# Reordering VectorE's work and folding the first layer's biases into a row of the weights

## The chip, the cores and the metric

The kernel runs on one core of one Trainium2 chip. The metric is the device time of one execution in microseconds (us); less is better. The core has five engines that run their own instruction streams and wait for each other through semaphores: TensorE (PE in the profile, with its weight loads as PEld), VectorE (DVE), ScalarE (ACT), GpSimd (POOL) and SyncE (SP). TensorE, ScalarE and VectorE share the accumulator memory PSUM, here 8 banks of 512 float32 columns; the rest lives in SBUF.

## The reference, cut to what matters

For 64 images: 36 patch tokens from a small convolution-like projection are normalised and joined with 128 text tokens, which gives 164 tokens of 128 features. Then come one attention layer with rotary positions and biases, and one transformer layer with attention and a mixture of experts (64 experts, two per token, a capacity per expert).

```python
h = tokens(x) ; h = concatenate([h, txt], axis=1)            # (64, 164, 128)
h = h + attn(layernorm(h), Wqkv, bqkv, Wproj, bproj)         # 8 heads of 16, rotary, biases
h = h + ffn(layernorm(h), ...)                               # second layer:
  x1 = layernorm(x, ln1); x = x + attention(x1) @ wo         #   attention without rotary and biases
  x2 = layernorm(x, ln2)
  gate_v, gate_i = top_k(softmax(x2 @ wr), 2)                #   two experts per token
  pos = cumulative count of the expert's earlier choices; keep = pos < C
  x + sum over the two choices of  gate * keep * expert(x2)  #   w1, gelu, w2
```

The layer normalisation in front of the first attention has no gain and no shift, so the 128 values of a normalised row add up to zero.

## The kernel before, in words

After a first stage (patches to tokens, tables, buffers filled with zeros) comes the main loop over the images, two at a time (p = 0 and 1, each with its own set of buffers and its own four PSUM banks). Each image goes through attention twice (a = 0 the first layer, a = 1 the second). A third stage runs the experts block by block, and a last one adds the experts' results to the residual.

Every engine's stream in the main loop is written out by hand in `half(light, heavy)`: the *light* part of one image (normalise, turn, project, the row maxima of the scores) is interleaved with the *heavy* part of the other (scores, exponentials, weighted sums, denominators). A pair of images is four halves, in this text half 1 to half 4:

```python
def pair(n, more=True):
    half((1, 0, n), (0, 0, n))            # half 1: light is image 1, first layer
    half((0, 1, n), (1, 0, n))            # half 2: light is image 0, second layer
    half((1, 1, n), (0, 1, n))            # half 3: light is image 1, second layer
    half((0, 0, n + 1), (1, 1, n), more)  # half 4: light is image 0 of the next pair
```

In a half with light layer 0 (halves 1 and 4), VectorE adds the residual of the image before (`add_residual`, xm, L1172), takes its statistics, and in `rotate` makes the rotary form of queries and keys: products of the projections in PSUM with cosines (rt, L1268), an addition of a table of biases (`ropeb`, L1274), products of the partners with sines (L1268), the sum as bfloat16 (qkb, L1276), and the values with their bias (va, L1277). TensorE's `max_scores` (L601) waits for qkb (first group) and for va (second group); it stands in TensorE's stream behind the other image's scores (L561). In half 4 VectorE first looks at the next image (statistics) and normalises it (`normalize_image`, L1161), which waits for GpSimd's power (rs, L965); GpSimd does that after `scatter`, four indirect DMAs (slots_x, L1010) that it starts in halves 2 and 3.

In a half with light layer 1 (halves 2 and 3), VectorE adds the residual (h, L1172), takes statistics, waits for GpSimd's two steps (ve and rs, L972 and L975), normalises (xh, L1161), and goes on with `read_counts`, `find_slots` and the choice weights (L1210 to L1241) of the image before. `top_two` (L1189 to L1204: the two best experts, their indices, one-hot rows oh and their sum ohs) stands at the end of the half before. TensorE turns xh (L548), projects (L571, L574) once ScalarE has copied the turned rows (xhT, L815), and runs `counts` (L653 to L657: how often each expert was chosen) between the score groups (1,0) and (1,1) of L561. `counts` writes PSUM bank 1, so `project` of the second layer waits for `read_counts`. TensorE's `idle_products` (L627) compute nothing that is used. ScalarE computes the exponentials of the scores (L807) and, per image, one small exponential of the difference of the two best logits (e, L876) as soon as VectorE has it.

A half ends with qm (L1321), the scores' queries with the maxima added, from which the next half's scores start, and then with the denominators, and oT (L1284), which `out_project` (L634) needs.

## Time and profile before

| what | value |
|---|---|
| median of 3 runs | 2880.99 us (2873.3 to 2888.45) |
| the profiled execution | 2873.76 us, its span 2871.9 us |
| busy, share of the span | PE 80%, PEld 65%, DVE 64%, POOL 52%, ACT 37% |
| mean granted TensorE clock | 0.923 of 2.4 GHz |
| instructions | 66295 |

The first 180 us are the first stage, the main loop runs to about 2122 us, and the experts and the last stage take the rest. A busy TensorE is not TensorE at its peak, since ends of pipelined matmuls are modelled. The granted clock is the share of 2.4 GHz that TensorE was given; it is 1.0 or 0.5 in every stretch of the record.

How to read the views that the rows come from: a row of the timeline has start and duration in us, engine, line, operation, written tile <- read tiles, shapes and count, and in brackets the idle time of the engine just before it with what ended that idle time. A group by line has, behind the count, its busy us and the mean ns of one, then the idle time before it. A stretch has start:end, its length, the busy us of PE, PEld, DVE, ACT and POOL with the count of instructions, the granted clock, the DMA engines' busy share and GB/s. A DMA issue has the KB of one and the median us from issue to landing.

### The profile page before, as it was taken

Reading aid. Unit: us, or ns where it says so; the run is one execution under the profiler, and the core shown is the slowest. Engines: PE = TensorE matmul, PEld = TensorE weight load, DVE = VectorE, ACT = ScalarE, POOL = GpSimd, SP = SyncE. Lnnn points to the kernel's source line nnn. Section 1 sums busy time; section 2 is a strip of 40 time slices with the busy share of each in tenths; the row PEclk is TensorE's granted clock in tenths of the full one; section 3 lists DMA queues with packets and bytes.
Section 4 is the critical chain, followed back from the end, with each engine's and each line's share of the span. In section 5 each row is a group of like instructions: output and inputs, shape, how many; then the busy total and the mean of one; then the engine's idle time right before and its main releaser. Section 6 shows DMA issues by size and latency. Waiting matters only on the chain.

```text
span 2871.9 us, 66295 instructions
## 1 busy us (share of the span) xinstructions
PE 2287.6 (80%) x19725; PEld 1869.2 (65%) x19726; DVE 1832.1 (64%) x5459; ACT 1064.3 (37%) x2544; POOL 1496.6 (52%) x1834
## 2 busy tenths in 40 slices
PE   3648899888888898888898889888866777777750
PEld 3436677766667776767676677766755777777750
DVE  3347777777777777777777777777763334444448
ACT  0014344344334434344444444443333444444430
POOL 0224655555555555565656655555554445555540
PEclk9769999999999989999999999999988999999985
DMA  7870000000000000000000000000014444411126
GB/s 184 192 140 12 19 12 12 12 12 12 17 11 11 12 12 13 13 9 9 10 10 14 8 9 9 9 10 12 8 40 119 141 139 130 123 53 27 25 49 194
DMA packets 182118, 133.01 MB, mean 46 GB/s; under 512 B 43036, under 2 KB 161385, under 8 KB 182088
## 3 DMA queue, kind: packets, MB, share of 16 engines
q10 hardware_dynamic: 89760, 62.00, 9.2%
q1 hardware_dynamic: 55752, 58.56, 6.7%
q0 software_dynamic: 36576, 12.07, 2.2%
q8 instruction: 16, 0.26, 0.0%
q14 instruction: 14, 0.11, 0.0%
HBM read 78.98 MB, written 68.51 MB: 51 GB/s over the span
## 4 chain that ended last, share of the span: by engine, by line
PE 38%; DVE 21%; issue 15%; POOL 9%; DVEq 6%; ACT 5%; SPq 3%; DMA 2%; ACTq 1%; POOLq 0%
PE ps L561 7%; PE ps L759 5%; PE ps L620 5%; PE ps L766 4%; DVE rt L1268 4%; PE ps L571 4%; POOL slots_x L1010 3%; PE ps L627 3%; PE ps L601 3%; DVEq L1407 2%; POOL rs L965 2%; DVE qkb L1276 2%; DVE stat L1150 2%; ACT big L807 2%; PE ps L634 2%
## 5 line engine op out<-in xcount | busy, mean ns | idle before, releaser
L561 PE MATMUL ps<-qm,keys 128*82 128x164 f32 x4096 | 672.8, 315 | 25.9 <-DVE qm L1321 24.4
L807 ACT ACTIVATE big<-ps 82x656 f32<-82x656 f32 x512 | 362.9, 709 | 738.4 <-PE ps L561 738.4
L561 PEld LDWEIGHTS ps<-qm,keys 128*82 128x82 f32 x4096 | 579.8, 158 | 85.8 <-issue 57.5
L1180 DVE TENSOR_REDUCE mx<-ps 82x4 f32<-82x656 f32 x512 | 413.6, 835 | 163.3 <-PE ps L601 152.4
L1010 POOL DMA_INDIRECT slots_x<-x,scu x256 | 366.7, 1433 | 110.8 <-issue 110.8
L905 ACT ACTIVATE big<-ps,b1c 128x128 f32<-128x128 f32 x912 | 262.2, 368 | 347.9 <-PE ps L759 347.1
L1060 POOL DMA_INDIRECT choice_y<-big,eu x228 | 239.8, 1052 | 288.7 <-DVE big L1403 133.6
L759 PE MATMUL ps<-big,keys 128*128 128x128 f32 x1824 | 257.6, 286 | 140.8 <-DVE big L1396 137.7
L759 PEld LDWEIGHTS ps<-big,keys 128*128 128x128 f32 x1824 | 227.9, 197 | 158.1 <-issue 154.5
L1029 POOL TENSOR_TENSOR qk<-rt 128x656 f32<-128x656 f32 x64 | 143.6, 2244 | 338.8 <-DVE rt L1268 338.8
L1393 DVE COPY keys<-spare 128x512 f32 x228 | 142.7, 626 | 205.7 <-issue 132.6
L627 PE MATMUL ps<-zeros,ident 128*128 128x512 bf16 x703 | 260.6, 434 | 0.0
L829 ACT ACTIVATE keys<-qk 32x328 f32<-32x328 f32 x512 | 241.8, 472 | 14.3 <-POOL qk L1029 8.2
L766 PE MATMUL ps<-spare,big 128*128 x1824 | 246.3, 279 | 0.0
L601 PE MATMUL ps<-qkb 16*82 16x164 bf16 x2048 | 167.3, 255 | 88.6 <-ACT va L853 43.5
L766 PEld LDWEIGHTS ps<-spare,big 128*128 128x128 f32 x1824 | 225.9, 195 | 1.6 <-issue 0.7
L601 PEld LDWEIGHTS ps<-qkb 16*82 16x82 bf16 x2048 | 80.2, 115 | 214.0 <-ACT qkb L848 55.6
L571 PE MATMUL ps<-xhT,wqk 128*128 128x164 f32 x1024 | 178.6, 318 | 45.8 <-ACT xhT L815 37.0
L620 PE MATMUL ps<-big,va 82*32 82x164 f32 x4096 | 178.4, 317 | 24.7 <-ACT big L807 24.6
L571 PEld LDWEIGHTS ps<-xhT,wqk 128*128 128x128 f32 x1024 | 147.1, 192 | 62.7 <-ACT xhT L815 47.3
L620 PEld LDWEIGHTS ps<-big,va 82*32 82x32 f32 x4096 | 123.9, 113 | 54.2 <-ACT big L807 36.6
L972 POOL TENSOR_SCALAR ve<-mv 82x2 f32<-82x2 f32 x64 | 11.9, 185 | 266.1 <-DVE mv L1155 266.1
(175 smaller groups left out, 3671.6 us busy)
## 6 DMA issues: line engine op xcount, KB each, us to landing
spare<-in_w SPq DMA_DIRECT2D x128, 256.0 KB
slots_x<-zeros ACTq DMA_DIRECT2D x4, 5289.0 KB, 55.2
big<-slots_x ACTq DMA_DIRECT2D x228, 64.5 KB
choice_y<-zeros ACTq DMA_DIRECT2D x32, 328.0 KB
store<-in_x SPq DMA_DIRECT2D x64, 108.0 KB
big<-choice_y ACTq DMA_DIRECT2D x16, 320.0 KB
spare<-choice_y ACTq DMA_DIRECT2D x16, 320.0 KB
slots_x<-x,scu POOLq DMA_INDIRECT x256, 4.0
```

The lines of the kernel that those rows point to most:

```text
L561: ins = pe.matmul(bank(p, j, HALF, g * N, (g + 1) * N), keys[p][:, j, g, s * HALF:(s + 1) * HALF], qm[p][:, g, :], start=True, stop=True)
L571: pe.matmul(bank(p, g // 2, 128, (g % 2) * N, (g % 2 + 1) * N), (wqk0 if a == 0 else wqk1)[:, g, :], xhT[p][:, :], start=True, stop=True)
L601: ins = pe.matmul(bank(p, j, HALF, g * N, (g + 1) * N), qkb[p][r:r + HD, g, s * HALF:(s + 1) * HALF], qkb[p][r:r + HD, 2 + g, :], start=Tr ...
L620: ins = pe.matmul(ps[32 * j:32 * j + 32, 4 * p, g * N:(g + 1) * N], va[p][:, s, 4 * g + j, :], pT[p][:, s, 2 * j + g, :], start=(s == 0), ...
L627: pe.matmul(bank(p, 3, 128, 0, 512), ident[:, :].bitcast(BF16)[:, 0:128], zeros[:, :].bitcast(BF16)[:, 0:512], start=True, stop=True)
L759: pe.matmul(ps[:, 2 + f, 0:128], w1c[p % 2][:, f * 128:(f + 1) * 128], eT[p % 2][:, :], start=True, stop=True).then_inc(h_ps, 1)
L766: ins = pe.matmul(ps[:, 6 + p % 2, 0:128], hT[p % 2][:, f, :], wring[:, bass.ds(b, 1), F + f * H:F + (f + 1) * H].rearrange("p o h -> p (o ...
L807: act.activation(pT[p][:, s, 4 * half:4 * half + 4, :].rearrange("p (b g) n -> p b (g n)", b=2), R[p][0:HALF, 2 * half:2 * half + 2, 0:2 * ...
L829: ins = act.activation(keys[p][32 * j:32 * j + 32, j, :, :], qk[p][32 * j:32 * j + 32, 2:4, :], ACT.Identity)
L905: act.activation(hT[p % 2][:, f, :], ps[:, 2 + f, 0:128], ACT.Gelu_apprx_tanh, bias=b1c[:, bass.ds(look[0], 1), f]).then_inc(gelu_done, 1)
L1010: pool.indirect_dma_start(slots_x[0:SLOTS, :], bass.IndirectOffsetOnAxis(ap=scu[p][:, t, k:k + 1], axis=0), x2[p][:, t, k, :], None, bound ...
L1180: dve.tensor_reduce(mx[p][:, s, :].rearrange("p (g j r) -> p j g r", g=2, j=4)[:, b:b + 2, :, HD], R[p][0:HALF, b:b + 2, 0:2 * N].rearrang ...
```

## The change

1. The biases of the first layer's queries, keys and values: the last of the 128 rows of the first layer's weights is subtracted from the other 127 (normalised rows add up to zero, so the last feature is minus the sum of the others), and the biases are put in its place. ScalarE copies the first 127 rows of the turned tile into a tile of its own, imT, whose row 127 is one. `rotate` loses its addition of `ropeb`, the tables for it are not made, and the values are copied by ScalarE (`copy_values`), between two of its exponentials, in place of VectorE.
2. `top_two` is cut in two. Its first part (best two, indices, difference) goes behind the statistics of the second layer's light half, ahead of xh; the second (`one_hot`) goes behind xh.
3. `counts` goes behind the turn of xh in TensorE's stream, ahead of `project`, and into bank 2; its wait on `read_counts` goes from `project` to `max_scores`.
4. The choice weights (exponential, sum, reciprocal, products) are made once for all images ahead of the last stage, from a tile that holds all differences; `find_slots` keeps its four steps for the slots.
5. `normalize_image` goes behind the first two maxima of its half. In half 3, `read_counts` goes behind the look at the next image, and on GpSimd `deviations(1)` goes ahead of `deviations(0)`.
6. Two more DMAs at the start: the last weight row is broadcast to 127 partitions, for queries and keys (127 x 1024 float32) and for values (127 x 128); the tables bqk0 and bv0 go.

```diff
@@ tables and first stage
-            (trif[:, :], tri), (ropet[:, :, :], rope), (bqk0[:, :], b_qk0),
-            (wqk0[:, :, :], w_qk0), (wv0[:, :], w_v0), (bv0[:, :], b_v0.broadcast_to([HALF, H])), (wo0[:, :, :], w_o0),
+            (trif[:, :], tri), (ropet[:, :, :], rope),
+            (wqk0[0:H - 1, :, :], w_qk0[0:H - 1]), (wqk0[H - 1:H, :, :], b_qk0),
+            (lastqk, w_qk0[H - 1:H].broadcast_to([H - 1, 8, H])), (wv0[0:H - 1, :], w_v0[0:H - 1]),
+            (wv0[H - 1:H, :], b_v0), (lastv, w_v0[H - 1:H].broadcast_to([H - 1, H])), (wo0[:, :, :], w_o0),
...
-            for g in range(4):
-                dve.tensor_scalar(ropeb[:, g, :], ropet[:, g, :], bqk0[:, g:g + 1], None, ALU.mult)
...
+            dve.tensor_tensor(wqk0[0:H - 1, :, :], wqk0[0:H - 1, :, :], lastqk, ALU.subtract)
+            dve.tensor_tensor(wv0[0:H - 1, :], wv0[0:H - 1, :], lastv, ALU.subtract).then_inc(tables_step, 1)
@@ TensorE
             def project(p, a, n):
                 pe.wait_ge(xT_ready[p], c2(n, a))
-                if not first(n) and a == 1:
-                    pe.wait_ge(cnt_read[p], c1(n - 1))
...
             def max_scores(p, a, n, s, i):
...
                     pe.wait_ge(qkb_ready[p], c2(n, a))
+                    if a == 1 and not first(n):
+                        pe.wait_ge(cnt_read[p], c1(n - 1))
...
                         scores(hp, ha, hn, 1, 0)
-                    if not first(lnum):
-                        counts(lp, lnum - 1)
-                    if heavy:
                         scores(hp, ha, hn, 1, 1)
                     pe.wait_ge(xh_ready[lp], c2(lnum, 1))
                     turn(lp, 0, xh[lp], xT_ps[lp])
+                    if not first(lnum):
+                        counts(lp, lnum - 1)
                     project(lp, 1, lnum)
@@ ScalarE
                     exponentials(hp, ha, hn, 0, 1)
+                if la == 0 and more:
+                    act.wait_ge(rope_step[lp], lnum * 2 + 1)
+                    copy_values(lp, v_ready0)
+                if heavy:
                     exponentials(hp, ha, hn, 1, 0)
...
                     copy_logits(hp, hn - 1)
-                    act.wait_ge(idx_ready[hp], c1(hn - 1))
-                    act.activation(e2[hp][:, :], dif[hp][:, :], ACT.Exp).then_inc(e2_ready[hp], 1)
@@ GpSimd
                 if la == 1:
                     deviations_twice(lp, lnum)
+                if la == 1:
+                    deviations(1, lp, lnum)
                 if next_image:
                     deviations(0, heavy[0], heavy[2] + 1)
                 if la == 1:
-                    deviations(1, lp, lnum)
                     normalize(1, lp, lnum, h1, xin, xin_ready)
@@ VectorE
                 dve.wait_ge(slot_step[p], n * 4 + 4)
...
-                dve.wait_ge(e2_ready[p], c1(n))
-                dve.tensor_scalar(gt[p][:, :, 1], e2[p][:, :], 1.0, None, ALU.add).then_inc(slot_step[p], 1)
...
+            def choice_weights():
+                both = gate[:, :].rearrange("p (c k) -> p c k", k=2)
+                dve.wait_ge(weight_step, 1)
+                dve.tensor_scalar(weight[1], weight[0], 1.0, None, ALU.add).then_inc(weight_step, 1)
...
                                       ).then_inc(rope_step[p], 1)
-                    if m == 0:
-                        dve.wait_ge(rope_step[p], n * 3 + 1)
-                        dve.tensor_tensor(rt[p][:, 0:4, :], rt[p][:, 0:4, :], ropeb[:, :, :], ALU.add).then_inc(rope_step[p], 1)
...
-                dve.tensor_tensor(va[p][:, :, :, 0:HD],
...
                     add_residual(lp, 0, lnum)
                     statistics(1, lp, lnum, h1)
+                    if not first(lnum):
+                        top_two(lp, lnum - 1)
                     normalize(1, lp, lnum, h1, 1, xh, xh_ready)
                     if not first(lnum):
-                        read_counts(lp, lnum - 1)
+                        one_hot(lp, lnum - 1)
                     if next_image:
                         look_at_image(heavy[0], heavy[2] + 1)
                     if not first(lnum):
+                        read_counts(lp, lnum - 1)
                         find_slots(lp, lnum - 1)
-                    if next_image:
-                        normalize_image(heavy[0], heavy[2] + 1)
                 else:
                     if next_image:
                         look_at_image(heavy[0], heavy[2] + 1)
-                        normalize_image(heavy[0], heavy[2] + 1)
...
-                if more:
-                    for s in range(2):
+                for s in range(2):
+                    if more:
                         for i in range(2):
                             maxima(lp, la, lnum, s, i)
+                    if s == 0 and next_image:
+                        normalize_image(heavy[0], heavy[2] + 1)
...
-                if heavy and heavy[1] == 0 and not first(heavy[2]):
-                    top_two(heavy[0], heavy[2] - 1)
...
-            for p in range(2):
-                dve.wait_ge(gate_done[p], B // 2)
+            choice_weights()
```

## Rows read from the trace of the kernel before

**Rows 1.** The tile qm: its instruction (min/median/max ns, first and last start).
```profile
L1321 DVE TENSOR_TENSOR qm<-qk,ps x128: 495/497/498, 186.5 to 2122.0; 128x328 f32<-128x328 f32 x128
```
**Rows 2.** Stretches in us: the loop, then two pairs of it.
```profile
186.50:2122.00 1935.50, 1720.06 (x15342) 1345.16 (x15342) 1408.99 (x4012) 784.05 (x1585) 1110.68 (x1315) 0.95 0.05 12
1349.70:1409.00 59.30, 51.76 (x485) 40.64 (x484) 44.59 (x129) 24.68 (x50) 35.56 (x43) 1.00 0.05 10
1164.80:1226.80 62.00, 55.54 (x485) 43.78 (x484) 44.76 (x128) 24.77 (x50) 34.15 (x40) 0.92 0.05 10
```
**Rows 3.** Timeline of half 1 of the pair at 1349.70 us.
```profile
1351.65 1.04 PE L634 MATMUL ps<-wo,oT 128*82 128x128 f32 x8
...
1355.33 0.84 DVE L1274 TENSOR_TENSOR rt<-rt,ropeb 128x656 f32<-128x656 f32 x1
1355.37 2.39 PE L561 MATMUL ps<-qm,keys 128*82 128x164 f32 x16
...
1356.96 0.84 DVE L1276 TENSOR_TENSOR qkb<-rt 128x656 bf16<-128x656 f32 x1
...
1357.80 0.71 ACT L807 ACTIVATE big<-ps 82x656 f32<-82x656 f32 x1 [0.40 <-PE ps L561]
1357.86 0.15 PEld L601 LDWEIGHTS ps<-qkb 16*82 16x82 bf16 x4 [0.38 <-DVE qkb L1276]
...
1358.19 0.15 PEld L601 LDWEIGHTS ps<-qkb 16*82 16x82 bf16 x4 [0.18 <-DVE va L1277]
```
**Rows 4.** Groups by line: ScalarE's copy of the second layer's values.
```profile
L853 ACT ACTIVATE va<-ps 82x256 f32<-82x256 f32 x64 | 24.4, 381 | 0.0
```
**Rows 5.** Timeline of half 4 of the same pair.
```profile
1396.58 1.40 POOL L1010 DMA_INDIRECT slots_x<-x,scu  x1 [0.30 <-issue]
...
1396.86 1.04 PE L634 MATMUL ps<-wo,oT 128*82 128x128 f32 x8
...
1399.10 0.60 DVE L1161 TENSOR_SCALAR xh<-hin,mv,rs 82x128 f32<-82x128 f32 x2 [1.77 <-POOL rs L965]
1399.62 0.41 DVE L1172 TENSOR_TENSOR xm<-ps,xin 82x256 f32<-82x256 f32 x1
...
1404.25 0.15 PEld L601 LDWEIGHTS ps<-qkb 16*82 16x82 bf16 x4 [0.84 <-DVE qkb L1276]
```
**Rows 6.** Timeline of the start of half 2 of the same pair.
```profile
1364.47 0.34 DVE L1189 MAX8 v<-lg 82x8 f32<-82x64 f32 x2
1364.61 1.10 PE L634 MATMUL ps<-wo,oT 128*82 128x128 f32 x8
...
1365.54 0.17 DVE L1197 CAST ix<-i 82x4 f32<-82x4 uint32 x1
...
1366.34 0.41 DVE L1172 TENSOR_TENSOR h<-ps,hin 82x256 f32<-82x256 f32 x1
...
1367.96 1.32 PE L561 MATMUL ps<-qm,keys 128*82 128x164 f32 x8
...
1368.88 0.59 DVE L1161 TENSOR_SCALAR xh<-h,mv,rs 82x128 f32<-82x128 f32 x2 [1.22 <-POOL rs L975]
...
1369.53 0.36 PE L548 MATMUL ps<-ident,xh 82*128 82x82 f32 x2 [0.25 <-DVE xh L1161]
...
1370.47 1.38 PE L571 MATMUL ps<-xhT,wqk 128*128 128x164 f32 x8 [0.58 <-ACT xhT L815]
```
**Rows 7.** Groups by line: two additions of GpSimd.
```profile
L1029 POOL TENSOR_TENSOR qk<-rt 128x656 f32<-128x656 f32 x64 | 143.6, 2244 | 338.8 <-DVE rt L1268 338.8
...
L1001 POOL TENSOR_TENSOR x<-xh,be2r 82x512 f32<-82x512 f32 x64 | 80.8, 1263 | 0.0
```
**Rows 8.** Timeline: ScalarE's entry into the loop; VectorE's into the last stage.
```profile
174.89 0.31 ACT L813 ACTIVATE xhT<-ps 128x164 f32<-128x164 f32 x1 [33.09 <-issue]
...
2792.97 1.14 DVE L1422 SCALAR_TENSOR_TENSOR big<-big,gate,store 82x128 f32<-82x128 f32 x4 [11.38 <-DMA big<-choice_y]
```
**Rows 9.** DMA issues: the zeros of the first stage.
```profile
slots_x<-zeros ACTq DMA_DIRECT2D x4, 5289.0 KB, 55.2
```

More of the change, by code:

```diff
@@ L119, in program @@
         rs = [two(f"rs{l}", [HALF, 2, 2]) for l in ln]
+        imT = two("imT", [128, N])
         xhT = two("xhT", [128, N])
@@ L150, in program @@
         i8 = two("i8", [HALF, 2, 8], U32)
-        dif = two("dif", [HALF, 2])
-        e2 = two("e2", [HALF, 2])
+        dif = sb("dif", [HALF, 2 * B])
         ix = two("ix", [HALF, 2, 2])
@@ L159, in program @@
         pos = two("pos", [HALF, 2, 2])
-        keep = two("keep", [HALF, 2, 2])
         mnp = two("mnp", [HALF, 2, 2])
@@ L164, in program @@
         off = two("off", [HALF, 2, 2])
-        gt = two("gt", [HALF, 2, 2])
         store = sb("store", [128, 2 * B * H])
@@ L170, in program @@
         gate = sb("gate", [HALF, 2 * B * 2])
+        weight = [t[:, :, :].rearrange("p t e -> p (t e)") for t in before]
         with ExitStack() as early:
@@ L825, in copy_logits, with copy_values @@
                                ACT.Identity).then_inc(lg_ready[p], 1)
+            def copy_values(p, done):
+                act.activation(va[p][:, :, :, 0:HD],
+                               ps[0:HALF, 4 * p:4 * p + 2, 2 * N:2 * N + H].rearrange("p t (h d) -> p t h d", d=HD),
+                               ACT.Identity).then_inc(done[p], 1)
             def spread_keys(p, a, n):
@@ L883, in tail @@
                 for p in range(2):
-                    act.wait_ge(idx_ready[p], c1(n))
-                    act.activation(e2[p][:, :], dif[p][:, :], ACT.Exp).then_inc(e2_ready[p], 1)
+                    act.wait_ge(scu_ready[p], c1(n))
+                act.activation(weight[0], dif[:, :], ACT.Exp).then_inc(weight_step, 1)
             schedule(act, half, tail)
@@ L1232, in find_slots @@
                 dve.tensor_tensor(scu[p][:, :, :], slf[p][:, :, :], off[p][:, :, :], ALU.add).then_inc(scu_ready[p], 1)
[L1234 to L1242 removed]
+            def choice_weights():
+                both = gate[:, :].rearrange("p (c k) -> p c k", k=2)
+                dve.wait_ge(weight_step, 1)
+                dve.tensor_scalar(weight[1], weight[0], 1.0, None, ALU.add).then_inc(weight_step, 1)
+                dve.wait_ge(weight_step, 2)
+                dve.reciprocal(weight[1], weight[1]).then_inc(weight_step, 1)
+                dve.wait_ge(weight_step, 3)
+                dve.tensor_tensor(both[:, :, 0], both[:, :, 0], weight[1], ALU.mult)
+                dve.tensor_tensor(weight[0], weight[0], weight[1], ALU.mult).then_inc(weight_step, 1)
+                dve.wait_ge(weight_step, 4)
+                dve.tensor_tensor(both[:, :, 1], both[:, :, 1], weight[0], ALU.mult).then_inc(gate_done, 1)
+                dve.wait_ge(gate_done, 1)
             def denominators(p, a, n):
```

81 lines of the change are left out of this document (36 added, 45 removed).

## The prediction, made before the change was run

> **What bounds the kernel now.** I read the page for the stages, then the chain of waits and the timeline of the main loop, since nearly all edits lie there. The loop's unit is the half, which ends with qm. There are 128 of these, the first at 186.5 and the last at 2122.0 us [rows 1]: 127 steps in 1935.5 us, 15.24 us each, 60.96 us per pair of four halves. Over that stretch TensorE is busy 1720 us, 89%, VectorE 73%, GpSimd 57%, ScalarE 41% [rows 2]. So TensorE sets the pace, but not alone: its order is fixed, and in each half it stands a few times for VectorE, ScalarE or, by way of VectorE, GpSimd. Two things make a pair. The pair at 1349.70 us ran at granted clock 1.00 throughout and took 59.30 us; the pair at 1164.80 us was granted 0.92 and took 62.00 us; the loop's mean is 0.95 [rows 2]. I call 59.30 the bare pair, and the 1.66 us by which the mean pair exceeds it the cost of the clock. Within the bare pair I followed the chain of waits half by half, and sum what the change takes from it.
>
> **Half 4, GpSimd's part.** TensorE's L634 ends at 1396.86 + 1.04 = 1397.90, so VectorE could make xm then. It starts xm at 1399.62, 1.72 later, because `normalize_image` stands ahead of it and waits 1.77 us for GpSimd's power, which stands behind the last scatter DMA (1396.58 + 1.40 = 1397.98) [rows 5]. The change puts `normalize_image` behind two maxima, so xm no longer waits for it. What this gives at the next gate of TensorE, the start of L601: in half 4 it comes 1404.25 - 1396.86 = 7.39 us after L634 started, in half 1, which has no next image, 1357.86 - 1351.65 = 6.21 us [rows 3, 5]. The difference, 1.18 us, is what I take. Below, nothing speaks for less than 0.9: the moved normalisation (0.60) would then delay the second maxima by about 0.3, half its length, since these wait for TensorE otherwise. Above it is 1.72.
>
> **Halves 1 and 4, `rotate`.** The addition L1274 (0.84) and the values' addition leave VectorE. qkb would then be done up to 0.84 earlier, and the weight load of L601's first group stands idle 0.38 us for qkb, the second 0.18 for va [rows 3]. But TensorE is still in the 16 score matmuls ahead of it, which end at 1355.37 + 2.39 = 1357.76, only 0.10 before that load; because loads run ahead of matmuls, the idle 0.38 is the upper part of what can be had for the first group. For the second the two idles add up if the values come in time. They come from ScalarE: its exponential at 1357.80 waits 0.40 us for TensorE, and the copy, by the same copy for the second layer, takes 0.381 [rows 3, 4]. So it fits in that gap by 0.02 us; without the gap it would push the next exponential by at most 0.38. I take 0.33 per half, 0.66 per pair; the ends are 0.10 (matmuls decide) and 0.56 (both idles).
>
> **Halves 2 and 3, `top_two`.** From the first MAX8 at 1364.47 to the index copy at 1365.54, the part that moves takes 1.07 us, and the index copy to h another 0.80. L634 ends at 1364.61 + 1.10 = 1365.71, and h starts at 1366.34: 0.63 late, with VectorE busy on this work. The part that moves goes into the 1.22 us in which VectorE waits for GpSimd ahead of xh: 1.07 in 1.22, so xh is not delayed, by 0.15 us. The one-hot part goes behind xh [rows 6]. So h, and xh with it, come up to 0.63 earlier. But TensorE turns xh only after L561's last group, which ends at 1367.96 + 1.32 = 1369.28, 0.25 before L548 [rows 6]; so 0.25 is had at once, and the five small matmuls of `counts`, gone from ahead of that group, add a little. `counts` now stands between turn and `project`, behind the sum of the one-hot rows: up to 0.80 us behind xh by the rows above, then the five matmuls, against 1370.47 - 1369.53 = 0.94 between L548 and L571. That is about level. All queued behind it (`project`, then ScalarE's qkb) would wait too. I take 0.28 per half, 0.56 per pair, near the idle time that the row shows; the ends are 0 (the one-hot rows come late) and 0.63 (h decides alone).
>
> On these one-hot operations a rule of the Trainium skill speaks against the change. GpSimd's addition L1029 takes 2.244 us for 656 columns, where L1001 takes 1.263 for 512; in proportion 656 would take 1.62 [rows 7], and L1029 starts together with VectorE's qkb addition, 0.84 long, of two SBUF operands [rows 3]. The Trainium skill, SBUF — State Buffer, section "SBUF: two separate sides", says that a VectorE operation with two SBUF inputs and a GpSimd operation exclude each other for a whole instruction, whichever came first going on; the excess agrees. It would also hold VectorE: this is the third rival below, worked out from rows.
>
> **Costed at nothing.** The four gate operations per image leave VectorE where it then waits for TensorE's L601, and one dynamic address more in `find_slots` eats some of that; if the cover were gone, they would be a gain. ScalarE's small exponential leaves ahead of scores that TensorE has queued anyway. `choice_weights`, five operations on 128 columns, stands ahead of the last stage, where VectorE waits 11.38 us for a transfer [rows 8]; without that cover it would cost one to two us once. The wait on `read_counts` goes to `max_scores`; VectorE's counts come right behind the one-hot rows (in half 3 behind the look at the image, about 0.9 us more), and L601 starts only after `project` and ScalarE's copy. GpSimd's `deviations(1)` ahead of `deviations(0)` lets the scatter start earlier, and what waited for it is moved anyway.
>
> **The start.** ScalarE enters the loop only at 174.89 us, after 33.09 us behind its own queue of zero transfers [rows 8], so VectorE's tables were hidden and their removal gives nothing. The new broadcast moves 127 x 1024 x 4 bytes, 0.52 MB, on the same engines; by the zeros' 5.289 MB in 55.2 us [rows 9] that is at most 5.4 us; two tables go. I take +2.5, between 0 and 5.4.
>
> **The sum.** Bare pair: 59.30 - 1.18 - 0.66 - 0.56 = 56.90. The cost of the clock, now 1.66: the granted clock falls behind the thin stretches of TensorE, where it stands for qkb and xm in halves 1 and 4 or for ScalarE in halves 2 and 3. The first kind is filled, the second is not touched, so I keep 1.1, between 0 and 1.66. The mean pair is 58.0 instead of 60.96: 2.96 x 127/4 = 94 us. With the start, 2873.8 - 94 + 2.5 = 2782 us against this execution. The median of the runs shown is 7.2 us above it, so 2789.
>
> **Rivals.**
> - *The gain is swallowed, and the clock stays.* TensorE's matmuls decide in `rotate` (0.10 per half), the one-hot order gives nothing, half 4 gives 1.0, and the clock keeps its 1.66: 1.2 x 31.75 = 38 us less, 2.5 more, 2845. For it: TensorE at 89%, and the 0.10 above.
> - *All stretches at half clock vanish.* Mean pair 56.9: 129 us less, 2755. For it: a bare pair exists now. Against: nothing is changed in the waits for ScalarE.
> - *Port rival.* GpSimd's power for `deviations(1)` now runs while VectorE wants its one-hot operations of two SBUF operands. These two steps of GpSimd should take about the 1.22 us that VectorE waits for the two before them, and begin with xh, 0.59 long [rows 6]; they could hold the one-hot operations for up to 0.6 us. Then `counts` and with it `project` come 0.3 or more late, and halves 2 and 3 give nothing: mean pair 58.56, 76 us less, 2807. For it: the excess of L1029. Against: VectorE's own qkb keeps its 0.84 beside it.
> - *Slower: the clock falls more often.* Place: halves 2 and 3, where TensorE now waits inside `counts` and again for ScalarE. The pair at 62.00 us lost 2.70. With a bare pair of 56.9, twice that loss in every pair gives 62.3, 1.34 x 31.75 = 43 us more, 2926; it decides from a loss above 4.06 per pair. Against: `counts` fills a gap rather than making one.
>
> **How the numbers follow.** Forecast 0.45, swallowed 0.2, no half clock 0.13, port 0.17, more half clock 0.05 (near 4 us per pair it is no change). Nothing of these is certain to its end, so 0.82 lies in the range. 0.5% of 2881, 14 us, is about what a measurement of this kernel can tell from no change. Faster 0.93, same 0.03, slower 0.04. The range takes the first four cases with room for the ends of the bounds: 2745 to 2850.
>
> **What would show it.** Steps of qm near 14.5 us on average instead of 15.24; xm in half 4 right behind L634; L601's load without the 0.38 idle; h right behind L634 and VectorE's wait ahead of xh nearly gone; L571 still 0.9 to 1.0 behind L548; mean granted clock in the loop above 0.95. Wrong would be: a new idle of TensorE ahead of `counts` (L653), exponentials pushed back by the copy of the values, or a bare pair near 58.

## The result and the profile after

The changed kernel took 2846.0 us (median of 4 runs, 2841.3 to 2850.2), the kernel before in the same comparison 2877.1 (2870.3 to 2888.5): ratio 0.9888, 95% interval 0.9849 to 0.9926. A second comparison of the same two gave 0.9867 (0.9835 to 0.9899). So it is faster, by 1.1 to 1.3%, where 3.2% was forecast. The direction holds and the time lies in the range, but the sum behind it does not hold: three stages moved by large amounts, two of them against the change.

The profiled execution after has a span of 2842.0 us, 29.9 less than before. The loop and the stage of the expert blocks in the windows of the changed kernel (us, then busy time of TensorE, its weight loads, VectorE, ScalarE and GpSimd, granted clock, DMA share, GB/s):

```profile
246.30:2054.00 1807.70, 1644.85 (x15341) 1294.85 (x15342) 1306.56 (x3637) 795.00 (x1586) 1119.40 (x1314) 0.98 0.05 12
2108.40:2752.40 644.00, 490.89 (x3849) 470.76 (x3849) 257.19 (x904) 263.69 (x904) 319.62 (x450) 0.94 0.30 86
```

and the blocks' stage of the kernel before:

```profile
2173.30:2781.30 608.00, 467.11 (x3849) 447.28 (x3849) 256.39 (x905) 259.65 (x904) 319.05 (x450) 0.98 0.31 91
```

The stage runs from the first to the last of VectorE's 228 result additions. The account of the 29.9 us, after less before: until the first qm 246.3 - 186.5 = +59.8; the loop 1807.7 - 1935.5 = -127.8 [rows 2]; from the last qm to the first result 54.4 - 51.3 = +3.1; the blocks +36.0, in code that the diff does not touch; behind them 89.6 - 90.6 = -1.0. The prediction had +2.5, -94 and nothing for the rest.

**The loop.** A pair that kept clock 1.00 throughout, half by half (from qm to qm):

```profile
1045.17:1057.86 12.69, 12.03 (x119) 10.04 (x118) 9.05 (x17) 5.49 (x11) 7.65 (x11) 1.00 0.00 0
1057.86:1073.40 15.54, 13.73 (x130) 10.76 (x130) 10.61 (x35) 7.62 (x17) 9.15 (x12) 1.00 0.03 7
1073.40:1088.80 15.40, 13.12 (x121) 9.66 (x120) 11.66 (x41) 6.72 (x13) 10.77 (x13) 1.00 0.09 20
1088.80:1101.41 12.61, 12.17 (x118) 9.89 (x116) 10.03 (x24) 5.21 (x10) 8.29 (x10) 1.00 0.10 22
```

and the four halves of the pair of the kernel before [rows 2]:

```profile
1349.65:1362.81 13.16, 12.22 (x119) 10.15 (x118) 10.16 (x20) 5.22 (x10) 7.75 (x10) 1.00 0.00 0
1362.81:1378.87 16.06, 13.84 (x130) 10.78 (x130) 11.15 (x39) 7.71 (x18) 10.19 (x13) 1.00 0.03 7
1378.87:1394.79 15.92, 13.24 (x121) 9.68 (x120) 12.10 (x45) 6.81 (x14) 8.60 (x11) 1.00 0.07 16
1394.79:1408.96 14.17, 12.46 (x118) 10.04 (x116) 11.20 (x26) 4.94 (x9) 9.03 (x10) 1.00 0.07 16
```

That is 56.24 us instead of 59.30: halves 1 to 4 are shorter by 0.47, 0.52, 0.52 and 1.56. The mean pair is 1807.7 x 4/127 = 56.94, so the clock's part, the mean pair less the quiet one, fell from 1.66 to 0.70.

The timeline of this pair, half 2 first (start, duration, and in brackets the idle time before it and what ended it):

```profile
1059.66 1.10 PE L634 MATMUL ps<-wo,oT 128*82 128x128 f32 x8
...
1060.60 3.50 PE L561 MATMUL ps<-qm,keys 128*82 128x164 f32 x24
1060.80 0.42 DVE L1174 TENSOR_TENSOR h<-ps,hin 82x256 f32<-82x256 f32 x1 [1.20 <-PE ps L634]
...
1063.36 0.60 DVE L1163 TENSOR_SCALAR xh<-h,mv,rs 82x128 f32<-82x128 f32 x2 [0.25 <-POOL rs L979]
...
1063.72 0.80 POOL L969 TENSOR_TENSOR rs<-ve,mhalf 82x2 f32<-82x2 f32 x1
...
1064.01 0.36 PE L548 MATMUL ps<-ident,xh 82*128 82x82 f32 x2
1064.07 0.42 DVE L1205 TENSOR_TENSOR oh<-iota,ix 82x256 bf16<-82x256 f32 x1
...
1064.80 0.22 PE L653 MATMUL ps<-ohs,trib 82*82 82x64 bf16 x1 [0.43 <-DVE ohs L1210]
...
1065.02 0.67 PE L569 MATMUL ps<-xhT,wqk 128*128 128x164 f32 x3
...
1090.86 1.04 PE L634 MATMUL ps<-wo,oT 128*82 128x128 f32 x8
...
1091.94 0.42 DVE L1174 TENSOR_TENSOR xm<-ps,xin 82x256 f32<-82x256 f32 x1 [0.61 <-PE ps L634]
...
1096.45 0.37 ACT L827 ACTIVATE va<-ps 82x256 f32<-82x256 f32 x1
...
1096.84 0.18 PEld L601 LDWEIGHTS ps<-qkb 16*82 16x82 bf16 x8 [0.22 <-issue]
```

Half 4: xm starts 0.04 behind the end of L634 (1091.90) instead of 1.72, and L601's load comes 5.98 behind L634's start instead of 7.39 [rows 5]. Both of L601's load groups stand in one row of eight, with no wait for qkb or va left. Half 2: h starts 0.04 behind the end of L634 instead of 0.63; VectorE's wait for GpSimd ahead of xh is 0.25 instead of 1.22 [rows 6]; L548 comes 4.35 behind L634's start, before it was 1369.53 - 1364.61 = 4.92. The 24 matmuls of L561 now stand without `counts` among them. `project` stays where it was behind L548, 1.01 instead of 0.94. One of the prediction's signs of being wrong did show, a new idle of TensorE ahead of `counts`: L653 waits 0.43 for the sum of the one-hot rows, and over all 64 of them 29.6 us. It costs little, since it stands where `project` waited for ScalarE's copy xhT before (37.0 us over 64, now 1.2).

**The start.** SyncE's issues in the changed kernel (start, duration, number):

```profile
18.99 0.55 SPq L421 DMA_DIRECT2D trif<-in_tri  x1
19.58 7.08 SPq L421 DMA_DIRECT2D ropet<-in_rope  x1
26.70 1.41 SPq L421 DMA_DIRECT2D wqk<-in_w_qk  x1
28.15 16.57 SPq L421 DMA_DIRECT2D wqk<-in_b_qk  x1
44.76 0.95 SPq L421 DMA_DIRECT2D big<-in_w_qk  x1
45.75 25.11 SPq L421 DMA_DIRECT2D wv<-in_w_v  x1
70.90 17.69 SPq L421 DMA_DIRECT2D wv<-in_b_v  x1
...
118.31 6.94 SPq L414 DMA_DIRECT2D store<-in_x  x19
```

and the first constant and the first patches behind them in the kernel before:

```profile
17.24 0.89 SPq L421 DMA_DIRECT2D trif<-in_tri  x1
44.00 15.60 SPq L414 DMA_DIRECT2D store<-in_x  x12
```

The constants' issues hold the queue from 18.99 to 118.31 us, and the patches behind them (L414) wait; before, the constants took 17.24 to 44.00. What the transfer engines do meanwhile (columns as above):

```profile
73.00:88.00 15.00, 0.00 (x0) 0.00 (x0) 0.00 (x0) 0.00 (x0) 0.00 (x0) 0.50 0.06 26
88.00:118.00 30.00, 0.00 (x0) 0.00 (x0) 0.00 (x0) 0.00 (x0) 0.00 (x0) 0.50 0.94 209
```

For 15 us the share is 0.06, one transfer engine of sixteen, at 26 GB/s, and no compute engine works. The Trainium skill, DMA: Bandwidth & Descriptors, section "Why a DMA increments its semaphore by 16 and not by 1", says that a transfer uses the largest number of engines up to 16 that divides the size of its slowest dimension, and names 127 partitions as a case that gets one. The trace agrees with its 0.06.

**The blocks.** One four-block iteration at full clock, VectorE, before and after:

```profile
2578.48 0.29 DVE L1403 TENSOR_TENSOR big<-ps,big 128x128 f32<-128x128 f32 x1 [0.67 <-PE ps L766]
2581.55 0.62 DVE L1393 COPY keys<-spare 128x512 f32 x1 [2.78 <-issue]
```

```profile
2526.81 0.29 DVE L1409 TENSOR_TENSOR big<-ps,big 128x128 f32<-128x128 f32 x1 [0.67 <-PE ps L765]
2530.10 0.62 DVE L1399 COPY keys<-spare 128x512 f32 x1 [3.00 <-issue]
```

Between the last result of one iteration and the first copy of the next VectorE only branches and loads registers, the same instructions in both kernels, and needs 0.22 us longer. A quiet iteration (from every fourth result to the next) takes 10.35 us instead of 10.14. Over 57 iterations that is 12 of the 36 us. The other 24 go with the clock: 21 of the 56 steps between iterations have a stretch at half clock, before 6, and such a step takes some 1.6 us more.

### The profile page after: what moved, and what is told of

It is laid out like the page before. It is cut to its first block, busy times and chain, and to the rows that moved or that the text cites. A ratio compares the mean times of both kernels' runs of the same rounds, so it can differ in the third digit from the quotient of the medians.

```text
span 2842.0 us, 65794 instructions
## 1 busy us (share of the span) xinstructions
PE 2237.6 (79%) x19725; PEld 1843.9 (65%) x19726; DVE 1725.3 (61%) x5075; ACT 1079.4 (38%) x2545; POOL 1506.5 (53%) x1834
## 4 chain that ended last, share of the span: by engine, by line
PE 56%; DVE 13%; issue 8%; ACT 6%; DVEq 6%; SPq 5%; POOL 3%; DMA 3%; POOLq 0%; ACTq 0%
PE ps L561 14%; PE ps L620 6%; PE ps L569 6%; PE ps L758 5%; PE ps L765 5%; PE ps L634 4%; SPq L421 3%; PE ps L627 3%; DVE mx L1182 3%; PE ps L581 3%; DVEq L1413 2%; PE ps L601 2%; PE ps L610 2%; PE ps L572 2%; ACT big L806 2%
## 5 line engine op out<-in xcount | busy, mean ns | idle before, releaser
L561 PE MATMUL ps<-qm,keys 128*82 128x164 f32 x4096 | 638.5, 307 | 30.5 <-DVE qm L1328 29.0
L561 PEld LDWEIGHTS ps<-qm,keys 128*82 128x82 f32 x4096 | 565.5, 153 | 84.1 <-issue 51.0
L758 PE MATMUL ps<-big,keys 128*128 128x128 f32 x1824 | 269.6, 294 | 150.1 <-DVE big L1402 146.9
L758 PEld LDWEIGHTS ps<-big,keys 128*128 128x128 f32 x1824 | 239.7, 205 | 167.7 <-issue 164.1
L627 PE MATMUL ps<-zeros,ident 128*128 128x512 bf16 x703 | 241.1, 404 | 0.0
L765 PEld LDWEIGHTS ps<-spare,big 128*128 128x128 f32 x1824 | 236.9, 203 | 1.4 <-issue 0.5
L601 PE MATMUL ps<-qkb 16*82 16x164 bf16 x2048 | 156.0, 250 | 77.5 <-ACT va L827 43.5
L601 PEld LDWEIGHTS ps<-qkb 16*82 16x82 bf16 x2048 | 70.9, 112 | 194.9 <-issue 59.3
L969 POOL TENSOR_TENSOR rs<-ve,mhalf 82x2 f32<-82x2 f32 x192 | 149.3, 777 | 16.1 <-POOL ve L966 0.2
L634 PE MATMUL ps<-wo,oT 128*82 128x128 f32 x1024 | 138.2, 278 | 1.7 <-DVE oT L1289 1.7
L1280 DVE TENSOR_TENSOR rt<-ps,ropet 128x656 f32<-128x656 f32 x128 | 107.8, 842 | 51.7 <-PE ps L572 33.1
```

The lines of the kernel that those rows point to most:

```text
L561: ins = pe.matmul(bank(p, j, HALF, g * N, (g + 1) * N), keys[p][:, j, g, s * HALF:(s + 1) * HALF], qm[p][:, g, :], start=True, stop=True)
L601: ins = pe.matmul(bank(p, j, HALF, g * N, (g + 1) * N), qkb[p][r:r + HD, g, s * HALF:(s + 1) * HALF], qkb[p][r:r + HD, 2 + g, :], start=Tr ...
L627: pe.matmul(bank(p, 3, 128, 0, 512), ident[:, :].bitcast(BF16)[:, 0:128], zeros[:, :].bitcast(BF16)[:, 0:512], start=True, stop=True)
L634: ins = pe.matmul(bank(p, 2, HALF, t * H, (t + 1) * H), oT[p][:, g, t * HALF:(t + 1) * HALF], (wo0 if a == 0 else wo1)[:, g, :], start=(g ...
L758: pe.matmul(ps[:, 2 + f, 0:128], w1c[p % 2][:, f * 128:(f + 1) * 128], eT[p % 2][:, :], start=True, stop=True).then_inc(h_ps, 1)
L765: ins = pe.matmul(ps[:, 6 + p % 2, 0:128], hT[p % 2][:, f, :], wring[:, bass.ds(b, 1), F + f * H:F + (f + 1) * H].rearrange("p o h -> p (o ...
```

## The experiments

**The start.** Four kernels run together: the changed kernel again; with whole weight rows; with only the copies of the freed row in 127 rows; and the kernel before with only the transfers of the changed one.

Whole rows:

```
-  (wqk0[0:H - 1, :, :], w_qk0[0:H - 1]), (wqk0[H - 1:H, :, :], b_qk0),
-  (lastqk, w_qk0[H - 1:H].broadcast_to([H - 1, 8, H])), (wv0[0:H - 1, :], w_v0[0:H - 1]),
-  (wv0[H - 1:H, :], b_v0), (lastv, w_v0[H - 1:H].broadcast_to([H - 1, H])),
+  (wqk0[:, :, :], w_qk0), (lastqk, b_qk0.broadcast_to([H, 8, H])),
+  (wv0[:, :], w_v0), (lastv, b_v0.broadcast_to([H, H])),
...
+  a[w], a[last] = np.concatenate([a[w][:H - 1], a[last]]), a[w][H - 1:]
```

> The changed kernel as it is, a second time. If the longer start belongs to its transfers, the first qm comes at about 246 us again (242 to 250). If the 36 us that the expert blocks took longer (first to last of the 256 result additions in 644.0 us, before 608.0) were that one execution, that stretch is near 608 now; if they belong to the kernel, it is 640 to 648 again. The ratio to before should be 0.989.

> The changed kernel, with the bias rows put as row 127 of the two weight arrays, so that each weight tile comes in one transfer of 128 rows, and with the copies of the freed row sent to 128 rows (the last one unused). Theory of the one engine (a transfer of 127 rows is carried by one of the 16 transfer engines, at the 24 GB/s seen from 73 to 88 us, so that the two pieces of 508 KB and the two of 63.5 KB need 47 us there and hold up all that is queued behind them): first qm back to 187 to 195 us, ratio 0.968 to 0.972, some 2790 us. Theory of the copying (reading one row of 4 KB over a hundred times is what is slow): first qm stays above 215 us. Theory of the order (19 transfers ahead of the patches instead of 16, and those of one row are slow): first qm at about 235 us with two transfers fewer.

The copies in 127 rows: `(lastqk[0:H - 1], b_qk0.broadcast_to([H - 1, 8, H]))`, the same for `lastv`, the rest as with whole rows.

> As the kernel with whole weight rows, but the copies of the freed row go to 127 rows, as in the changed kernel. One engine: 508 + 63.5 KB at 24 GB/s are 24 us, so about half of the 60 us comes back: first qm at 205 to 225 us. Copying: first qm as high as with 128 rows of copies. If the start is back near 187 us, the weights' 127 rows alone, or the bias rows of one partition, were the cause.

The transfers alone, in the kernel before (the rows stay those of the weights; lastqk and lastv are loaded and not used):

```
-  (wqk0[:, :, :], w_qk0), (wv0[:, :], w_v0),
+  (wqk0[0:H - 1, :, :], w_qk0[0:H - 1]), (wqk0[H - 1:H, :, :], w_qk0[H - 1:H]),
+  (lastqk, w_qk0[H - 1:H].broadcast_to([H - 1, 8, H])), (wv0[0:H - 1, :], w_v0[0:H - 1]),
+  (wv0[H - 1:H, :], w_v0[H - 1:H]), (lastv, w_v0[H - 1:H].broadcast_to([H - 1, H])),
```

> The kernel before, its loop untouched, with the transfers of the changed kernel: both weight tiles in 127 rows and 1 row, and the copies of row 127 to 127 rows (loaded and not used). One engine: first qm at 235 to 250 us instead of 186.5, the loop still 60.9 us per pair, the whole 1.017 to 1.024 of before. If the start is late in the changed kernel for what VectorE or ScalarE do there, the first qm stays below 195 us and the ratio is 1.000 to 1.003. If the later expert blocks depend on when they begin, their length (608.0 before) moves here too, with no other edit.

The tile qm (first and last start) with whole rows, with the copies in 127 rows, and in the kernel before with the transfers alone:

```profile
L1327 DVE TENSOR_TENSOR qm<-qk,ps x128: 495/497/498, 186.6 to 1992.2; 128x328 f32<-128x328 f32 x128
```

```profile
L1327 DVE TENSOR_TENSOR qm<-qk,ps x128: 495/497/498, 216.9 to 2022.5; 128x328 f32<-128x328 f32 x128
```

```profile
L1325 DVE TENSOR_TENSOR qm<-qk,ps x128: 495/497/498, 247.5 to 2161.3; 128x328 f32<-128x328 f32 x128
```

The first qm of the changed kernel, run again, comes at 244.7 us, with whole rows at 186.6, with half of the bytes in 127 rows at 216.9 (one run, 2806.1 us), and in the old kernel with the new transfers at 247.5, ratio 1.0202 (1.0173 to 1.0231). So the transfers alone make the late start, and the copying as such does not: with 128 rows it is still made. Whole rows: 2790.7 us, ratio 0.9701 (0.9673 to 0.9730). The blocks' stage (which the first expectation counts as 256 additions; it is 228) took 654.8, 654.9, 639.5 and, in the old kernel, 614.9 us: long in the changed kernel each time, whenever it begins, and short in the old one.

Whether it is the count of rows that matters or how it divides:

```
-  (wqk0[0:H - 1, :, :], w_qk0[0:H - 1]),
+  (wqk0[0:112, :, :], w_qk0[0:112]), (wqk0[112:H - 1, :, :], w_qk0[112:H - 1]),
...
```

> The changed kernel with each of its four transfers of 127 rows cut in two, of 112 (7 times 16) and of 15 rows; nothing else, so four transfers more on the queue. If it is the count that can't be spread over 16 transfer engines, 112 rows go over all of them, and even if the 15 rows lie on one engine (60 KB and 7.5 KB, twice) that is 5.6 us at 24 GB/s: first qm at 187 to 200 us, ratio 0.968 to 0.974 (the blocks at 640 to 655 us as in the changed kernel). If any transfer of fewer than 128 rows is slow, or the rows of the biases into one partition are, or the number of transfers: first qm at 235 us or later, ratio 0.985 or more.

First qm at 188.3 us, the whole 2782.2 us, ratio 0.9680 (0.9632 to 0.9728), with four transfers more and both one-row transfers kept. It is how the rows divide. The issue behind the weights, which held the queue for 16.57 us, is an ordinary one again:

```profile
26.18 3.25 SPq L422 DMA_DIRECT2D wqk<-in_w_qk  x2
29.47 0.25 SPq L422 DMA_DIRECT2D wqk<-in_b_qk  x1
```

**The loop, one part at a time,** each put alone into the kernel before.

Biases in the freed row (`fold`, with whole rows):

```
-  dve.tensor_tensor(rt[p][:, 0:4, :], rt[p][:, 0:4, :], ropeb[:, :, :], ALU.add)
-  dve.tensor_tensor(va[p][:, :, :, 0:HD], ps[...], bv0[...], ALU.add).then_inc(v_ready0[p], 1)
+  act.activation(va[p][:, :, :, 0:HD], ps[...], ACT.Identity).then_inc(v_ready0[p], 1)
...
```

> The kernel before with the biases in the freed row alone (one transfer of 128 rows per weight; the rotary addition and the values' addition gone from VectorE, the values copied by ScalarE). The prediction's term: halves 1 and 4 of a quiet pair 0.33 us shorter each, the others unchanged, 21 us in the loop and a few more from the clock, 1935 to about 1905 us. By the difference of the two traces: half 1 shorter by 0.46. Rival: the two idles of the weight loads do not add, 0.10 per half, 6 us. Where the parts hide one another, the three single parts sum to less than the 3.07 us of a quiet pair and the 127 us of the loop.

The next image later (`image`):

```
-  look_at_image(...); normalize_image(...)
+  look_at_image(...)
   for s in range(2):
       for i in range(2): maxima(lp, la, lnum, s, i)
+      if s == 0 and next_image: normalize_image(heavy[0], heavy[2] + 1)
```

> The kernel before with only the normalisation of the next image moved behind two maxima, and GpSimd's two deviations exchanged. The prediction's term: half 4 shorter by 1.18 us, nothing else, 37 us in the loop; with the clock's part 1935 to about 1885 us. Rival: half 4 gains 1.55 (all of it comes from here), or less than 0.9 because qkb is late for the next matmuls as soon as xm is early.

The choice of experts in another order (`choice`): `top_two` ahead of `normalize`, `one_hot` behind it, `counts` behind `turn`, `choice_weights` once.

> The kernel before with only the choice of experts in another order: the top two ahead of the normalisation, the one-hot rows behind it, the counts behind the turn, the weights of the choices once at the end. The prediction's term: halves 2 and 3 shorter by 0.28 us each, 18 us in the loop. By the difference of the two traces: 0.53 each, 34 us. Rival (GpSimd holds the one-hot operations): nothing. Half clock: the prediction keeps what falls behind halves 2 and 3, so the low time of the loop, 207 us before, would not change by more than 40 us here.

The first two, and not the third (`fold` and `image`, whole rows):

> Whole weight rows, the biases in the freed row and the moved normalisation, but the choice of experts as before. VectorE's block loop begins at instruction 716 as in the kernel with the fold alone, where a quiet iteration took 10.13 us, so the stage should take 607 to 615 us. Loop: quiet halves 12.69, 16.08, 15.93 and, if the two gains in half 4 add (0.92 and 1.24 from 14.16), 12.0, if they share what TensorE stood for, 12.3 to 12.6. That is a quiet pair of 56.7 to 57.3, against 56.24 with all three parts. The prediction gave the order of choices 0.56 of that; the trace of this part alone 0.73. With the clock's part at 0.2 to 0.4, as in the two parts alone (30 and 44 us at half clock), the loop is 1807 to 1830 us, about what it is with all three parts (1806 to 1811, 58 to 76 us at half clock): then the choice order is worth nothing in the whole, as its gain in the quiet pair goes back to the clock. If it is worth its 0.7, the loop is 1830 to 1840.

A quiet pair of `fold`, halves 1 to 4:

```profile
1000.30:1012.99 12.69, 12.03 (x119) 10.04 (x118) 9.06 (x17) 5.48 (x11) 7.73 (x11) 1.00 0.00 0
1012.99:1029.07 16.08, 13.86 (x130) 10.77 (x130) 11.16 (x40) 7.71 (x18) 10.17 (x13) 1.00 0.04 8
1029.07:1045.00 15.93, 13.24 (x121) 9.68 (x120) 12.11 (x46) 6.81 (x14) 8.59 (x11) 1.00 0.08 18
1045.00:1058.23 13.23, 12.27 (x118) 9.94 (x116) 10.01 (x23) 5.22 (x10) 8.98 (x10) 1.00 0.10 22
```

Half 4 of `image`:

```profile
1070.78:1083.70 12.92, 12.19 (x118) 10.01 (x116) 11.20 (x25) 4.94 (x9) 7.76 (x10) 1.00 0.09 21
```

Halves 2 to 4 of `choice`:

```profile
1036.29:1051.83 15.54, 13.72 (x130) 10.76 (x130) 10.61 (x36) 7.61 (x17) 9.19 (x12) 1.00 0.03 7
1051.83:1067.23 15.40, 13.11 (x121) 9.66 (x120) 11.57 (x41) 6.72 (x13) 9.75 (x12) 1.00 0.08 19
1067.23:1081.70 14.47, 12.46 (x118) 10.05 (x116) 11.21 (x26) 4.94 (x9) 9.11 (x11) 1.00 0.09 21
```

Half 4 of `fold` and `image`:

```profile
1044.87:1057.48 12.61, 12.17 (x118) 9.88 (x116) 10.03 (x23) 5.21 (x10) 7.97 (x10) 1.00 0.09 22
```

All six kernels, in us, each from one trace; the clock's part is the mean pair less the quiet pair:

```
kernel            quiet halves 1 to 4         quiet pair  mean pair  clock's part  loop
before            13.16  16.06  15.92  14.17    59.30      60.96      1.66      1935.5
fold              12.69  16.08  15.93  13.23    57.93      58.17      0.24      1846.9
image             13.15  16.08  15.93  12.92    58.08      58.47      0.39      1856.5
choice            13.17  15.54  15.40  14.47    58.58      59.76      1.18      1897.3
fold and image    12.68  16.08  15.93  12.61    57.30      58.16      0.86      1846.5
changed kernel    12.69  15.54  15.40  12.61    56.24      56.94      0.70      1807.7
```

As whole kernels `fold`, `image` and `choice` took 2781.9, 2816.8 and 2835.6 us (one run each, `image` with a late start; see the end), the kernel before in the same comparison 2881.2; `fold` and `image` together took 2786.1, ratio 0.9700 (0.9651 to 0.9749).

In the quiet pair each part moves the halves it was said to move. `fold` takes 0.47 from half 1 and 0.94 from half 4, `image` 1.25 from half 4, `choice` 0.52 each from halves 2 and 3. In half 4 `fold` and `image` share 0.63 of their 2.19 us, so that on top of `image`, `fold` gives 0.31 there. `choice` alone makes half 4 longer by 0.30, which is gone once the image is moved. The shown pair of `choice` has the reason: half 3 ends earlier but GpSimd's scatter does not, so its last DMA starts 2.08 us behind qm instead of 1.79, and VectorE waits 2.07 us instead of 1.77 for the power that `normalize_image` needs. `choice` is worth 57.30 - 56.24 = 1.06 in the whole, and the loop 39 us: the expectation that the clock would take that back is wrong. So is the one that `choice` alone would change the loop's time at half clock by at most 40 us: it fell from 207 to 146. But three traces of the old loop span 149 to 241 by themselves.

**The blocks.** Does the 0.22 us go with where VectorE's block loop stands in its program? Counted in instructions as the program is built, it begins at 691 in the changed kernel and at 734 before.

```
+  for _ in range(43):
+      dve.sem_inc(taken_ready, 1)
   block_order(dve, ...)
```

> The kernel with whole weight rows, and 43 semaphore increments that nobody waits for, on VectorE between the main loop and the expert blocks, so that the instructions of VectorE's block loop stand as far from the program's start as in the kernel before (734 instead of 691 instructions). The blocks' code is the same in both kernels, but a quiet iteration of four blocks takes 10.35 us in the changed kernel and 10.14 before, with the 0.22 us in VectorE's register loads (idle 3.00 us there instead of 2.78). Theory of the place: it goes with where the instructions stand, so a quiet iteration is 10.14 us again, fewer iterations fall to the half clock, and first to last result takes 605 to 620 us instead of 640 to 655; in all 35 to 45 us less than with whole rows alone, ratio 0.955 to 0.960. Rival, what the loop before leaves behind (the state of the transfers, the later gate weights, the clock): 640 to 655 us as before, ratio 0.970. The first qm stays at 187 us, the loop at 1806 us in both.

2752.2 us, ratio 0.9563 (0.9527 to 0.9600), against 0.9701 without the 43. VectorE's idle ahead of the first copy, and the stage:

```profile
2462.91 0.62 DVE L1398 COPY keys<-spare 128x512 f32 x1 [2.78 <-issue]
```

```profile
2052.50:2664.00 611.50, 470.66 (x3849) 450.70 (x3849) 256.40 (x904) 260.03 (x904) 318.98 (x450) 0.98 0.31 90
```

The reverse, 21 of the same increments at the same point of the kernel before:

> The kernel before, with 21 semaphore increments that nobody waits for on VectorE between the main loop and the blocks. VectorE's block loop then begins at instruction 755, which is 691 + 64, the place of the changed kernel but for 64 instructions. Theory of the place, if it repeats over 64 or a divisor of it: a quiet iteration of four blocks takes 10.35 us instead of 10.14, the stage 640 to 655 us instead of 608, ratio 1.010 to 1.017. If 43 increments helped only by their delay, or the place counts in another way: 605 to 620 us, ratio 1.000 to 1.003.

Ratio 0.9997 (0.9970 to 1.0023), idle 2.78 us, stage 614.6: the theory as it stood, with the place repeating over 64 instructions, missed. Four more numbers of increments in the kernel with whole rows, and then three controls (8 increments behind the block loop; one; 256):

> Whole weight rows, with 8 increments between the main loop and the blocks. Place: a quiet iteration of four blocks is either 10.35 us or 10.13 and nothing between, the stage 640 to 655 or 605 to 620. Delay: 10.35, and the stage little below 640 to 655, as 8 increments are a fifth of 43.

> As with 8 increments, but 16. Place, if it repeats over 16 instructions: as without increments, 10.35 us. If it repeats over 32 or more, either of the two. Delay: between 8 and 43.

> As with 8 increments, but 32. Place, if it repeats over 16 or 32 instructions: as without increments, 10.35 us, 640 to 655 us. If only over 64: 10.13 is as likely. Delay: nearly the gain of 43, 615 to 630 us.

> As with 8 increments, but 64. Place, if it repeats over 64 or a divisor of it: as without increments, 10.35 us, 640 to 655 us, although the delay is longer than with 43. Delay, or anything that more increments do: 10.13 us and 605 to 620 us, as with 43.

> Whole weight rows, with 8 increments on VectorE behind the block loop instead of ahead of it. Place: the block loop begins at instruction 691 as without increments, so a quiet iteration takes 10.35 us and the stage 640 to 655 us. If the increments themselves or the length of the program gave the time back: 10.13 us, 605 to 620 us.

> As with 8 increments ahead of the block loop, but one. Place: if the two idles of 0.07 and 0.12 us in the register loads come from a border between instructions, it falls one instruction earlier in the loop, and they move or go: 10.13 to 10.35 us. Delay: 10.35 us.

> As with 8 increments ahead of the block loop, but 256. Place, if it repeats over 128 or 256 instructions: 10.35 us and 640 to 655 us. If it repeats over more, or never: 10.13 us.

The run with no increments is a median of 5 and the one with 43 of 6; the others are single runs.

```
kernel with whole rows   loop begins at   VectorE's idle   stage    clock in it   run
no increments                 691            3.00         654.9      0.92       2790.7
8 behind the loop             691            3.00         644.2      0.94       2782.0
1                             692            3.00         636.3      0.96       2770.0
8                             699            2.78         604.7      0.99       2743.8
16                            707            2.78         607.6      0.99       2753.1
32                            723            2.78         608.4      0.99       2743.8
43                            734            2.78         611.5      0.98       2752.2
64                            755            2.78         613.3      0.97       2752.9
256                           947            2.98         643.9      0.93       2807.7
```

With 8 and with 256, the idle of one iteration:

```profile
2452.69 0.62 DVE L1398 COPY keys<-spare 128x512 f32 x1 [2.78 <-issue]
```

```profile
2495.97 0.62 DVE L1398 COPY keys<-spare 128x512 f32 x1 [2.98 <-issue]
```

It is the place. Increments behind the loop leave its idle at 3.00, so it is neither their presence nor the length of the program; 64 of them help and 256 do not, so it is no delay. (The 256 themselves take some 20 us: from the last qm to the first result it is 72.2 us instead of 52.7.) The loop is slow when it begins at 691, 692 and 947, quick at every other place tried, and the old kernel's 734 and 755 and the 716 of `fold` (idle 2.78, stage 607.2) are among these. That fits a border in the program that recurs after 256 instructions (128 is not excluded) and in these three cases falls into the head of the loop, so that each iteration crosses it. The Trainium skill, Runtime: NRT & Kernel Launch, section "Instruction fetch mechanics", says that instructions come in blocks of 256 and that crossing a border is mostly hidden. A repetition after 256 agrees with the first. If such a border is what lies there, it is not hidden here: the loop pays 0.20 to 0.22 us on every iteration. That it is one was not seen directly; what is shown is the place.

## Why the prediction was wrong

**The step that failed is the start**: "The new broadcast moves 127 x 1024 x 4 bytes, 0.52 MB, on the same engines; by the zeros' 5.289 MB in 55.2 us [rows 9] that is at most 5.4 us". The start cost 59.8. The zeros keep nearly all sixteen engines busy (share 0.94 in the stretch from 88 us on); four transfers of 127 rows, 1.17 MB together, go over one, 26 GB/s, and the cut of the weight tiles into 127 rows and one row, as much as the broadcast, was not priced at all. By that rate they are 45 us, while the zeros' transfers go on beside them; where the rest of the 59.8 comes from was not followed. The bound "between 0 and 5.4" was taken from bytes and one rate, though the count of rows had changed too. The Trainium skill's rule on the count of rows, cited above, would have pointed to it in the diff.

**The blocks were not in the sum.** 36 us came from code that the change leaves alone, since it shortens VectorE's program ahead of it. No row of the kernel before bears on that, and it shows only as a difference. That the time lies in the range is therefore luck: the loop gave 34 us more than forecast, the start took 57 and the blocks 36.

**The loop was sized too small**: -94 us forecast, -127.8 measured. By terms, per pair: half 4 with its share of `rotate` 1.18 + 0.33 = 1.51, measured 1.56, and the parts agree (`image` 1.25, `fold` on top of it 0.31). Half 1 0.33, measured 0.47: L601's load comes 6.05 instead of 6.21 behind L634, 0.16 of the first idle's 0.38, with no wait for qkb left; and without the wait for va the next scores (L561) start 0.30 instead of 0.60 behind that load, more than the second idle's 0.18. Halves 2 and 3, 0.28 each, measured 0.52: here "0.25 is had at once" was the wrong bound. With `counts` gone from ahead of L561's last group that group ends earlier too, and L548 follows h, 0.57 earlier, almost the whole 0.63 that was named as the upper end. Moving `top_two` and moving `counts` were not tried apart. Bare pair 56.24 instead of 56.90. The clock's part 0.70 instead of 1.1.

**The clock's reason does not hold.** The prediction said that filling halves 1 and 4 removes what falls behind them and leaves the rest. By the granted clock in the trace of the kernel before, 29 stretches at half clock begin inside the loop: none in half 1, 16 in half 2, 5 in half 3 and 8 in half 4. In the changed kernel those of half 4 are gone, as said, but of the 21 others 9 are left. `fold` alone, which leaves halves 2 and 3 as they were, has 3, `image` alone 5, `choice` 20, and `fold` and `image` together 11. These are single traces: the old loop, with only its transfers or its blocks altered, has 21 and 34 and took 1913.9 and 1942.4 us, so its clock's part lies anywhere from 0.98 to 1.88; in thirteen traces the changed loop took 1805 to 1811 us. That `fold` and `image` each take most of it is clear of this spread; what sets the rest stays open.

**What held**: `choice_weights` at nothing (behind the blocks 89.6 us, before 90.6), ScalarE's copy of the values beside its exponentials, `counts` about level behind L548 (1.01 instead of 0.94).

**The rivals.** The result lies 1 us from "swallowed", 2845, by chance: nothing of it is true, as the loop gave more than forecast and the loss is elsewhere. *Port*: oh starts at 1064.07 while GpSimd's L969 runs from 1063.72 to 1064.52, and takes its usual 0.42 us. In 62 of its 64 times oh starts inside such a power of GpSimd, and all 64 take 420 to 422 ns, so VectorE was not held, and halves 2 and 3 gained. By the rule of the Trainium skill that the prediction cites, oh would have stood until 1064.52; here the measurement decides (GpSimd's spans are rough). *No half clock* and *slower*: neither; 0.70 per pair remained.

With whole rows and the loop moved off its bad place, all the change's parts together give 0.9563: 126 us of 2881, about what the loop gained. Both repairs are outside what the change was about.

## What to carry to other kernels

When a change cuts a tensor by one row, price its transfers by how the new row count divides, not by their bytes: 127 rows cost what 112 and 15 do not. Look at what is queued behind a constant load, since here the loss was the patches' wait and not the load. And when a stage whose code is untouched changes its time, compare one quiet iteration of it instruction by instruction: idle instructions ahead of it show whether its place in the program is the cause. Try more than one number of them: here 8 gave the time back, and 1 and 256 did not.

## What the runs showed of the hardware beyond that

- Transfers of 127 rows run at 26 GB/s with a DMA share of 0.06 (73 to 88 us of the changed kernel); the same bytes cut into 112 and 15 rows, or in 128, take the start back to 187 to 188 us.
- The place of a loop of VectorE in its program costs or gives 0.20 to 0.22 us per iteration at its head, some 12 us in all; with the half clock that goes with it, the stage takes 636 to 655 us instead of 605 to 615.
- Each of two parts of the change alone nearly freed the loop of the half clock (0.24 and 0.39 us per pair, the old kernel 0.98 to 1.88); both together left 0.86, in one trace each.
- The start varies by itself: in the kernel with `image` alone, whose start is that of before, the first qm came at 207.0 us, as SyncE's constants took from 20.20 to 68.79 us.
